# Attention that is weighted feature by feature: weight sums spread over features, inputs read already turned, bf16 rows for mask and value bias, opening and end reordered

**Trace summary.** One profiled execution on the slowest core, in us unless ns is written; L12 is line 12 of the kernel. 1 busy time (PEld: TensorE's weight loads), 2 busy tenths in 40 slices (PEclk: granted clock), 3 DMA queues, 4 the chain that ended last, 5 costly groups with the idle time before them and its releaser, 6 DMA issues.

```text
span 131.4 us, 5022 instructions; the slowest of 8 cores (129.0 to 131.4 us)
## 1 busy us (share of the span) xinstructions
PE 119.6 (91%) x1817; PEld 92.5 (70%) x1817; DVE 96.4 (73%) x265; ACT 104.3 (79%) x322; POOL 83.7 (64%) x196
## 2 busy tenths in 40 slices
PE   7897589999999999999999999999999998999660
PEld 6766577867866666776767766668767778999650
DVE  4235508498989999989777798778887676657982
ACT  4236767777899999999999999999999668797430
POOL 6113270336578887787787777787777556776862
PEclk9999999999999999999999999999999999999997
DMA  4689810000000000000000000000000000000111
GB/s 73 147 179 217 271 41 0 7 0 5 2 5 2 0 5 7 0 5 0 0 5 0 5 2 7 0 5 0 5 0 0 7 2 0 27 0 25 30 50 40
DMA packets 4266, 3.87 MB, mean 29 GB/s; under 512 B 377, under 2 KB 3714, under 8 KB 4242
## 3 DMA queue, kind: packets, MB, share of 16 engines
q1 hardware_dynamic: 4050, 3.42, 10.8%
q0 software_dynamic: 32, 0.07, 0.2%
q10 hardware_dynamic: 160, 0.07, 0.2%
HBM read 3.03 MB, written 0.52 MB: 27 GB/s over the span
## 4 chain that ended last, share of the span: by engine, by line
PE 80%; ACT 5%; issue 5%; POOL 4%; DVE 3%; POOLq 1%; ACTq 0%; DVEq 0%
PE pt_bank L393 17%; PE score_banks L379 10%; PE ot_bank L407 10%; PE tail_bank L423 6%; PE proj_bank L339 5%; PE ot_bank L324 4%; PE proj_bank L359 4%; PE proj_bank L349 4%; PE score_banks L479 3%; PE score_banks L494 2%; PE proj_bank L468 2%; PE tail_bank L439 2%; ACT Vx L639 2%; ACT hidT L698 1%; PE proj_bank L363 1%
## 5 line engine op out<-in xcount | busy, mean ns | idle before, releaser
L783 DVE TENSOR_REDUCE row_max<-score_banks 128x8 f32<-128x512 f32 x48 | 32.1, 676 | 14.9 <-PE score_banks L379 14.9
L962 POOL TENSOR_TENSOR Kx<-KT,own_head 128x256 f32<-128x256 f32 x47 | 28.0, 617 | 17.8 <-ACT KT L620 17.8
L393 PE MATMUL pt_bank<-ident,shifted 128*128 128x128 f32 x192 | 29.6, 276 | 2.0 <-ACT PT L648 0.6
L791 DVE TENSOR_TENSOR shifted<-score_banks,row_max 128x512 f32<-128x512 f32 x48 | 30.7, 682 | 0.0
L648 ACT ACTIVATE PT<-pt_bank 128x512 f32<-128x512 f32 x48 | 28.8, 600 | 1.8 <-PE pt_bank L393 1.4
L393 PEld LDWEIGHTS pt_bank<-ident,shifted 128*128 128x128 f32 x192 | 21.3, 140 | 6.7 <-issue 6.4
L639 ACT ACTIVATE Vx<-proj_bank 64x64 f32<-64x64 f32 x96 | 21.4, 223 | 1.7 <-PE proj_bank L363 0.6
L989 POOL TENSOR_TENSOR a_scaled<-state,wide_rows 128x128 f32<-128x128 f32 x24 | 10.9, 456 | 13.2 <-ACT state L678 13.2
L379 PE MATMUL score_banks<-Kx,QT 32*64 32x256 f32 x384 | 17.0, 410 | 0.0
L407 PE MATMUL ot_bank<-PT,Vx 128*18 128x64 f32 x768 | 15.4, 221 | 0.0
L971 POOL TENSOR_TENSOR a_rstd<-a_var_eps,neg_half 128x1 f32<-128x1 f32 x24 | 13.8, 574 | 2.0
(11 more groups left out here) (95 smaller groups left out, 227.9 us busy)
## 6 DMA issues: line engine op xcount, KB each, us to landing
wide_rows<-wide SPq DMA_DIRECT2D x1, 704.0 KB, 9.5
w<-weights SPq DMA_DIRECT2D x2, 256.0 KB, 9.6
out<-state SPq DMA_DIRECT2D x8, 64.0 KB, 1.5
w_kqv<-weights SPq DMA_DIRECT2D x1, 384.0 KB, 10.3
c_in<-ctx SPq DMA_DIRECT2D x1, 256.0 KB, 6.5
state<-x SPq DMA_DIRECT2D x1, 256.0 KB, 6.8
w_qv<-weights SPq DMA_DIRECT2D x1, 128.0 KB, 3.6
c_in<-ctx SPq DMA_DIRECT2D x1, 128.0 KB, 3.5
```

The costliest lines, as they stand in the source:

```text
L393: last = nc.tensor.transpose(pt_bank[:, c * P:(c + 1) * P], shifted[:, g.par, h, 2 * c:2 * c + 2, :], ident[:, :])
L783: nc.vector.tensor_reduce(row_max[:, g.par, h, :].rearrange("p (r h) -> p r h", h=OWN), scores(h), AX.X, ALU.max).then_inc(max_ready[h], 1)
L791: nc.vector.tensor_tensor(shifted[:, g.par, h, :, :].rearrange("p (r h) k -> p r h k", h=OWN), scores(h), top.to_broadcast([P, 2, OWN, S]) ...
L962: last = nc.gpsimd.tensor_tensor(Kx[:, g.par, b, :, :], keys, own, ALU.mult)
```

**Starting point.**

| what | value |
|---|---|
| median time of 3 runs | 132.88 us (132.52 to 133.98) |
| the profiled execution's own time | 133.18 us |
| its span on the slowest core | 131.4 us |
| spans of the 8 cores | 129.0 to 131.4 us |
| granted TensorE clock, mean of each core | 0.982 to 0.997 |
| TensorE matmul busy | 119.6 us, 91% of the span |
| ScalarE busy | 104.3 us, 79% |
| VectorE busy | 96.4 us, 73% |
| GpSimd busy | 83.7 us, 64% |
| TensorE's share of the chain that ended last | 80% |

**Task.**

```python
# x, ctx: (128, 64, 128); mask: (128, 64)
q, k, v = relu(x @ Wq + bq), relu(ctx @ Wk + bk), relu(ctx @ Wv + bv)   # split in 16 heads
s = where(mask[:, None, :, None], q @ k.T / sqrt(8), 1e-9)
x = layernorm(softmax(s) @ v + x) * gamma + beta
y = layernorm(x + mha(x, x)) * g1 + b1       # mha: no relu, with an output projection
y = layernorm(y + mha(y, ctx)) * g2 + b2     # queries from y, keys and values from ctx
out = layernorm(y + relu(y @ W1 + b1) @ W2 + b2) * g3 + b3
```

**Modification.** The values of two neighbouring heads now lie in blocks of 32 columns with zeros around them, so that all 32 columns of a strip's four heads are written, 128 features on 128 partitions; two matmuls add into each. Eight further matmuls a tile, with a constant block of ones (`sum_up`), write to the same bank each head's sum of weights on each of its 8 features. VectorE takes the reciprocal of that whole 128x128 block and multiplies the weighted sums by it straight into `attnT`, which is projected in layers 1 and 2 and turned once in layer 0. The copies `OT` and of `attnT` by ScalarE, and the turns `turn_back` and `turn_attn`, are gone. The halves of a tile's scores are now pairs of heads of every strip, not strips. Host code lays a turned copy of x and ctx into `turned`, which is loaded in the form that layer 0 uses; x itself is loaded later in two halves. Mask and value bias are added by bf16 matmuls (the bias as three bf16 parts), in layer 0 alone. The output stage of a tile is taken one tile earlier than before, the last tiles and the feed-forward work are in a new order, and VectorE scales and shifts the feed-forward input of tiles 1 to 3.

```diff
-VC = DH + 1
+VC = 2 * DH
...
+        lay_masks = sb("lay_masks", [P, P], BF16)
+        lay_bias = sb("lay_bias", [P, P], BF16)
+        tile_of = sb("tile_of", [P, TILES], BF16)
+        bias_row = sb("bias_row", [P, 3, P])
+        bias_high = sb("bias_high", [P, 2, P], BF16)
...
+        Vx = sb("Vx", [P, SLOTS, 2, STRIPS, 3, VC])
+        sum_up = sb("sum_up", [P, 3, VC])
...
-        inv_sum = sb("inv_sum", [P, 2, PAIRS, 2])
-        attn = sb("attn", [P, 2, H, DH])
+        inv_sum = sb("inv_sum", [P, P])
...
+        turned_t = a["turned"].rearrange("(t n d) p -> d t n p", t=TILES, n=2)
...
+        def pair_values(g, b, c, j):
+            return Vx[:, g.slot, b, c, j:j + 2, :].rearrange("p u v -> p (u v)")
+        def pair_sums(j):
+            return sum_up[:, j:j + 2, :].rearrange("p u v -> p (u v)")
...
+            sp.dma_start(xcT[:, 0, 1, :], turned_t[:, 0, 1, :]).then_inc(turned_loaded[0], 16)
             sp.dma_start(w_qv0[:, :, :].rearrange("p m d -> p (m d)"), a["weights"][:, W_QV0:W_KQV])\
                 .then_inc(w_qv0_loaded, 16)
-            load(state, x_t, 1, 1, x_loaded[1])
-            sp.wait_ge(lay_zeroed, 1)
-            sp.dma_start(lay[0:1, 1, :], a["b_v0"].rearrange("(a n) -> a n", a=1)).then_inc(b_v_loaded, 16)
-            load(c_in, c_t, 2, 2, c_loaded[2])
-            load(state, x_t, 2, 2, x_loaded[2])
-            load(c_in, c_t, 4, 4, c_loaded[3])
-            load(state, x_t, 4, 4, x_loaded[3])
+            load_turned(1)
+            sp.wait_ge(lay_zeroed, 3)
+            for n in range(3):
+                sp.dma_start(bias_row[32 * n:32 * n + 1, 0, :], a["b_v0"].rearrange("(a n) -> a n", a=1))\
+                    .then_inc(b_v_loaded, 16)
+            load_turned(2)
+            load_turned(3)
+            load_x(0)
...
-            def weigh_values(g, h):
-                pe.wait_ge(pt_ready[h], g.n + 1)
-                if h == 0:
-                    pe.wait_ge(v_ready, g.n + 1)
-                    if g.n:
-                        pe.wait_ge(ot_copied, g.n)
-                    if g.n == G - 2:
-                        pe.wait_ge(attn_copied, Tile(G - 4).later() + 1)
+            def weigh_values(g):
+                pe.wait_ge(v_ready, g.n + 1)
+                if g.n:
+                    pe.wait_ge(attn_ready, g.n)
+                else:
+                    pe.wait_ge(q_ready, 2)
+                    pe.wait_ge(sums_set, 2)
+                pe.wait_ge(pt_ready[0], g.n + 1)
+                pe.wait_ge(pt_ready[1], g.n + 1)
                 for b in range(2):
-                    for c in range(HP):
-                        last = nc.tensor.matmul(
-                            ot_bank[32 * c:32 * c + 2 * VC, h * P + b * S:h * P + (b + 1) * S],
-                            Vx[:, g.slot, b, h * HP + c, :, :], PT[:, g.par, h, c, b * S:(b + 1) * S],
-                            start=True, stop=True)
-                if h == 1:
-                    last.then_inc(pv_done, 1)
-            def turn_back(g):
-                pe.wait_ge(ot_copied, g.n + 1)
-                if g.n == 0:
-                    pe.wait_ge(k_ready, 2)
-                else:
-                    pe.wait_ge(attn_ready, g.n)
-                if g.n == G - 1:
-                    pe.wait_ge(an.z_ready, G - 2)
-                for h in range(2):
-                    last = nc.tensor.transpose(tail_bank[:, h * P:(h + 1) * P], OT[:, g.par, h, :], ident[:, :])
-                last.then_inc(o_back, 1)
-            def turn_attn(g):
+                    for j in range(2):
+                        for c in range(STRIPS):
+                            nc.tensor.matmul(ot_bank[32 * c:32 * (c + 1), b * S:(b + 1) * S], pair_values(g, b, c, j),
+                                             PT[:, g.par, j, c, b * S:(b + 1) * S], start=(j == 0), stop=(j == 1))
+                for j in range(2):
+                    for c in range(STRIPS):
+                        last = nc.tensor.matmul(ot_bank[32 * c:32 * (c + 1), P:2 * P], pair_sums(j),
+                                                PT[:, g.par, j, c, :], start=(j == 0), stop=(j == 1))
+                last.then_inc(pv_done, 1)
+            def project_out(g):
                 pe.wait_ge(attn_ready, g.n + 1)
-                if g.n == G_ALONE:
-                    pe.wait_ge(ot_copied, G - 3)
-                    pe.wait_ge(f_copied, 1)
-                elif g.n == G_ALONE + 1:
-                    pe.wait_ge(ot_copied, G - 2)
-                nc.tensor.transpose(attn_t(g), attn[:, g.par, :, :], ident[:, :]).then_inc(attn_turned, 1)
-            def project_out(g):
-                pe.wait_ge(attn_copied, g.later() + 1)
-                if g.n == G - 3:
-                    pe.wait_ge(attn_ready, G - 1)
-                nc.tensor.matmul(tail_bank[:, TAIL_Y:TAIL_Y + P], attnT[:, g.par, :], w_o[:, g.layer - 1, :],
-                                 start=True, stop=True).then_inc(y_done, 1)
+                if g.n:
+                    pe.wait_ge(an.z_ready, g.n)
+                else:
+                    pe.wait_ge(v_ready, 3)
+                if g.n > G - 4:
+                    pe.wait_ge(f_taken, g.n - (G - 4))
+                if g.layer:
+                    last = nc.tensor.matmul(tail_bank[:, 0:P], attnT[:, g.par, :], w_o[:, g.layer - 1, :],
+                                            start=True, stop=True)
+                else:
+                    last = nc.tensor.transpose(tail_bank[:, 0:P], attnT[:, g.par, :], ident[:, :])
+                last.then_inc(y_done, 1)
...
             def invert(g):
-                dve.wait_ge(o_back, g.n + 1)
-                if TILES < g.n < G - 2:
-                    dve.wait_ge(y_done, g.later())
-                nc.vector.reciprocal(inv_sum[:, g.par, :, :], outputs()[:, :, :, DH]).then_inc(inv_ready, 1)
+                dve.wait_ge(pv_done, g.n + 1)
+                nc.vector.reciprocal(inv_sum[:, :], ot_bank[:, P:2 * P]).then_inc(inv_ready, 1)
             def normalise(g):
                 dve.wait_ge(inv_ready, g.n + 1)
-                if g.later() >= 2:
-                    dve.wait_ge(attn_turned, g.later() - 1)
-                inv = inv_sum[:, g.par, :, :].unsqueeze(3).to_broadcast([P, PAIRS, 2, DH])
-                nc.vector.tensor_tensor(attn[:, g.par, :, :].rearrange("p (c e) d -> p c e d", e=2),
-                                        outputs()[:, :, :, 0:DH], inv, ALU.mult).then_inc(attn_ready, 1)
+                if g.n >= 2:
+                    dve.wait_ge(y_done, g.n - 1)
+                nc.vector.tensor_tensor(attnT[:, g.par, :], ot_bank[:, 0:P], inv_sum[:, :], ALU.mult)\
+                    .then_inc(attn_ready, 1)
...
+            def lay_bias_parts():
+                dve.wait_ge(b_v_loaded, 48)
+                nc.vector.tensor_copy(lay_bias[0:1, :], bias_row[0:1, 0, :]).then_inc(bias_laid, 1)
+                nc.vector.tensor_copy(bias_high[:, 0, :], bias_row[:, 0, :]).then_inc(bias_parts, 1)
+                dve.wait_ge(bias_parts, 1)
+                nc.vector.tensor_tensor(bias_row[:, 1, :], bias_row[:, 0, :], bias_high[:, 0, :], ALU.subtract)\
+                    .then_inc(bias_parts, 1)
+                dve.wait_ge(bias_parts, 2)
+                nc.vector.tensor_copy(lay_bias[32:33, :], bias_row[32:33, 1, :]).then_inc(bias_laid, 1)
+                nc.vector.tensor_copy(bias_high[:, 1, :], bias_row[:, 1, :]).then_inc(bias_parts, 1)
+                dve.wait_ge(bias_parts, 3)
+                nc.vector.tensor_tensor(bias_row[:, 2, :], bias_row[:, 1, :], bias_high[:, 1, :], ALU.subtract)\
+                    .then_inc(bias_parts, 1)
+                dve.wait_ge(bias_parts, 4)
+                nc.vector.tensor_copy(lay_bias[64:65, :], bias_row[64:65, 2, :]).then_inc(bias_laid, 1)
```

More of the change, by code:

```diff
@@ L49 @@
 LOAD_OF = {t: n for n, tiles in enumerate(LOADS) for t in tiles}
+X_HALF = TILES // 2
 class Tile:
@@ L139, in build @@
         tail_bank = psum("tail_bank", [P, 512])
-        TAIL_Y, TURNED_AT, IN_AT = 2 * P, 3 * P, 2 * P
-        x_loaded = [sem(f"x_loaded{n}") for n in range(len(LOADS))]
-        c_loaded = [sem(f"c_loaded{n}") for n in range(len(LOADS))]
+        IN_AT, F_IN_AT = 3 * P, P
+        turned_loaded = [sem(f"turned_loaded{n}") for n in range(len(LOADS))]
+        first_x_loaded = sem("first_x_loaded")
+        x_loaded = [sem("x_loaded0"), sem("x_loaded1")]
         w_first_loaded = sem("w_first_loaded")
@@ L165, in build @@
         rows_ready = sem("rows_ready")
-        first_turned = sem("first_turned")
+        tile_of_set = sem("tile_of_set")
+        parts_zeroed = sem("parts_zeroed")
+        bias_parts = sem("bias_parts")
+        bias_laid = sem("bias_laid")
         first_keys = sem("first_keys")
@@ L201, in build @@
         block = ctx.enter_context(nc.Block())
-        x_t, c_t, out_t = (t.rearrange("(t p) d -> p t d", p=P) for t in (a["x"], a["ctx"], out))
+        x_t, out_t = (t.rearrange("(t p) d -> p t d", p=P) for t in (a["x"], out))
```

(214 more changed lines are left out.)

256 lines of the change are left out of this document (81 added, 175 removed).

**Predicted.** The prediction took VectorE, with the longer reciprocal, to become the bottleneck at 4.4 us a tile. It summed 132.9 + 7 (middle) - 5 (opening) - 1 (end) = 133.9 us and predicted 133.7, range 128.5 to 137.5.

**Effect.** The edit cost 6.3% of the run time.

The changed kernel takes 141.81 us (median of 4 runs, 141.50 to 141.99) where the kernel before takes 132.80 (4 runs). The ratio is 1.0627, 95% interval 1.0570 to 1.0683: 6.3% slower (the two medians by themselves give 1.068).

What follows compares the result with a forecast made beforehand.

Steps and rivals of the forecast that it cites:

- the middle: Second to last weighting: VectorE becomes the bottleneck at 4.4 us a tile against 4.08, over 22 tiles, 7 us more.
- All three terms of the sum: Added to 132.9 us: middle +7, opening -5, end -1, giving 133.9 us.
- The reciprocal's own time: On VectorE, each tile: 128 elements at some 7 ns each take 1.1 to 1.2 us, 0.9 more than 16.
- The opening: Start to first weighting: from 18.17 us to near 13 by turned inputs, joint key projection, no input copies; 5 us less.
- The end: Behind the last weighting: no copy and turn-back any more, about 1 us less.
- strongest way to the other side: Reciprocal streaming at the multiply's rate adds only 0.1 us; TensorE keeps 4.0 us a tile or less; 126 to 128 us.

**Why the prediction was wrong.**

The prediction was 133.7 us, in the range 128.5 to 137.5, with 0.40 given to slower by over 1%; measured were 141.8. The main cause of the loss is the one it feared: **the reciprocal of 128 instead of 16 elements a row on VectorE.** With the reciprocal alone cut back to 16 elements (which leaves 112 of the 128 inverses of tiles 1 to 23 out of the computation) the changed kernel took 129.9 us, 11.9 less. With nothing but the long reciprocal put in, the kernel before took 138.9 us where it otherwise took 133.5. The step that failed is the price of the middle: the forecast took a tile there to last as long as VectorE's summed work, and left out the wait of TensorE for VectorE. All three terms of the sum were mis-sized, the middle most.

- **The reciprocal's own time, inside the middle.** Forecast 1.1 to 1.2 us; measured 0.957, 6.3 ns for each further element. The shape was right, the size too high, and by its own arithmetic: 0.15 us and 128 elements of 7 ns are 1.05 us, and with (254 - 150) / 16 = 6.5 ns they are 0.98.
- **The middle, +7 us forecast: +11.0 measured.** From the second to the last weighting the time went from 89.8 to 100.8 us. The forecast took a tile for VectorE's summed work, 4.4 us, with TensorE near 4 and therefore out of it. In the steady stretch 4.45 us came out, but by another road, and that the two are near is luck: VectorE's work is 4.16 us (with the eight sum matmuls left out of tiles 1 to 23 it ran at that with no idle time, and 12 tiles took only 2.0 us more than before), and 0.29 us more come from a ring. A tile's output projection on TensorE waits for the residual sum of the tile before, which stands behind reciprocal and multiply on VectorE; the next weighting stands behind the projection, and the next reciprocal waits for that weighting. Such a ring is paid whole, though each engine by itself has time over. The forecast also spread one pace over all 22 tiles. Its 0.32 us a tile makes +2.2, +3.8 and +1.0 us for the stretches from the second to the 9th weighting, to the 21st and to the last; measured were +3.6, +5.3 and +2.2. The last three gaps took 16.1 us, 5.4 each, where they took 13.9. There VectorE does the feed-forward input too, behind the residual, and TensorE waits for it up to 2.08 us. Some 0.6 us of the 4.0 missed are a lower clock of TensorE (below), and 0.8 the second gap, which on this core took 5.1 us and on most others 4.3.
- **The opening, -5 us forecast: -3.3 at the first weighting (18.1 to 14.8), -2.9 at the second.** The mean of the 8 cores gives -3.2 at the first. Turned inputs did bring the work forward; but the value bias, now made of three bf16 parts, came late. The chain of the changed kernel's opening:

```profile
3.00 3.53 DMA bias_row<-b_v
6.94 0.30 DVE bias_row L796
7.51 0.62 DVE bias_high L800
8.15 0.61 DVE bias_row L802
8.79 0.23 DVE lay_bias L805
9.06 0.29 PE pt_bank L376
```

  The row lands at 6.5 us and VectorE is at its parts until 9.0; only then can the first tile's values be finished. The forecast priced none of this. It is read from the trace; no run took it away, so how much of the 2.1 us it makes stays open.
- **The end, -1 us forecast: +0.6 behind the last weighting.** The copy and the turns did go, but the last weighting is followed by a 0.97 us reciprocal, and on this core TensorE ran part of it at half its clock (below). On the three cores that kept full clock the end took 19.1 us where it took 19.3: 0.2 less and not 1.

The misses add up: 4.0 in the middle, 2.1 in the opening up to the second weighting, 1.6 at the end, 7.7 of the 7.9 us between 141.8 and the sum of 133.9. All three lean the same way: savings were counted whole, and added waits with 0.1 us a tile. The forecast's strongest way to the other side was a reciprocal at the multiply's rate, 126 to 128 us. The trace excludes it (957 ns against 292), and its price was too low as well: with only 16 elements, and so a still shorter reciprocal, the kernel took 129.9 us. The other way out, a loss well beyond VectorE's load, had no price.

The Trainium skill, page "VectorE: DVE Perf Modes", section "First, the fixed hardware budget", says that the reciprocal is an iterative divide with a repeat count of 8. That agrees with the trace in kind: an element cost 6.3 ns, against 1.01 ns in the multiply and the subtraction ((680 - 292) / (512 - 128)). Taken as eight cycles an element at the 0.96 GHz that the same page of the Trainium skill gives as VectorE's clock, it would be 8.3 ns, an estimate that the measured 6.3 does not bear out; the measurement decides.

**What to carry to other kernels.**

Do not spread a quantity over more elements to save a broadcast before an expensive elementwise operation: the sums here are 16 distinct numbers a row, and inverting each 8 times cost 0.70 us a tile, some 12 us of 142. Whether the 16 could be inverted first and spread afterwards, with the rest of the change kept, was not tried. When work moves from a full engine to another, add up the load of the one that receives it, and then also walk the ring: from one weighting to the next through every wait on both engines, since its length is a floor of its own (4.45 us a tile here, where VectorE's work was 4.16 and TensorE's 3.98). An order that opens one ring can lengthen another: with the output projection moved behind the second turn of the next scores the kernel got 6.8 us faster with the long reciprocal and some 3.5 slower with the short one.

**What the runs showed of the hardware.**

TensorE's clock fell in the end of the changed kernel. Rows of its slowest core, the busy times between 119 and 122.2 us (the clock is the third number from the end), and the chain:

```profile
119.00:122.20 3.20, 3.20 (x56) 2.56 (x54) 1.69 (x7) 1.70 (x4) 2.23 (x7) 0.50 0.00 0
```

```profile
118.80 1.51 PE score_banks L490 x8
120.31 1.01 PE ot_bank L424 x32
121.33 0.90 PE ot_bank L428 x16
...
124.07 0.89 PE score_banks L490 x8
```

The granted clock is 0.50, 1.2 GHz instead of 2.4, after TensorE had stood idle 1.13 and then 2.08 us waiting for VectorE (until 112.21 and 117.80). The first three groups took 3.42 us, and 0.89, 0.58 and 0.48 at full clock: about 1.5 us lost. All eight cores stood idle for the same 1.13 and 2.08 us, but only five (0, 1, 3, 5 and 7) fell to 0.50 there; cores 2, 4 and 6 kept 1.00. From the 21st weighting to the end the five took 35.7 to 36.1 us and the three 34.5 to 34.6. So the waits can cost a second time, in the clock, and the idle time alone does not settle whether they do. The kernel before shows no fall there; its longest two waits of TensorE in that part are 0.56 and 1.15 us. The Trainium skill, page "TensorE: Matmul & The Clock Gate", section "What's actually happening", says that the clock follows how busy the array has been of late. That fits the five cores; the three others, with the same waits, show that this trace does not tell when the clock falls.

Also not expected: TensorE stands still inside the sum matmuls of the second tile, behind the first two of 16 instructions, for 0.40 us on the slowest core of the changed kernel and for 1.87 us on that of the one with the short reciprocal. There one more core stood still, for 1.62 us, and the other six ran through the 16 instructions in 0.44 to 0.79 us. The 1.87 us were followed by a granted clock of 0.64 between 21 and 24 us, the 1.62 us by 1.00. The profile shows nothing that it waits for, and the cause stays open.
